# An expert's relu split over two engines in a fused recurrent and mixture-of-experts stage

## What was changed

The relu of the second half (`f = 1`) moves from ScalarE to VectorE, as one instruction that adds the bias column and takes the maximum with zero. On VectorE it stands after the slot's `ahead` steps and before `add_expert` of the unit before. The semaphore that counted both halves becomes one for each half; TensorE waits for each half's own count before it overwrites that half's bank, and for both before the second product.

```diff
-        hidden_out = pool.sem("hidden_out")
+        hidden_out = [pool.sem(f"hidden_out{f}") for f in range(FS)]
...
                 if u >= 1:
-                    pe.wait_ge(hidden_out, u * 2 + (f - 1))
+                    pe.wait_ge(hidden_out[f], u)
...
                 if tiles[0] == 0:
-                    pe.wait_ge(hidden_out, u * 2 + 2)
+                    for f in range(FS):
+                        pe.wait_ge(hidden_out[f], u + 1)
                     if u >= 2:
                         pe.wait_ge(y_added, (u - 1) * T)
...
-                    for f in range(FS):
-                        act.wait_ge(hidden_run, u * 2 + (f + 1))
-                        if f == 0 and u >= 2:
-                            act.wait_ge(y_run, u - 1)
-                        act.activation(hidden[e % 2][f][:, :], hidden_ps[f][:, :], ACT.Relu,
-                                       bias=b1_col[:, e * FS + f:e * FS + f + 1]).then_inc(hidden_out, 1)
+                    act.wait_ge(hidden_run, u * 2 + 1)
+                    if u >= 2:
+                        act.wait_ge(y_run, u - 1)
+                    act.activation(hidden[e % 2][0][:, :], hidden_ps[0][:, :], ACT.Relu,
+                                   bias=b1_col[:, e * FS:e * FS + 1]).then_inc(hidden_out[0], 1)
...
             for s in range(SLOTS):
                 for p, k in steps(s):
                     ahead(p, k)
-                if has_unit(s - LEAD - 1):
-                    add_expert(s - LEAD - 1)
+                u = s - LEAD
+                if has_unit(u):
+                    e = u % E
+                    dve.wait_ge(hidden_run, u * 2 + 2)
+                    if u >= 2:
+                        dve.wait_ge(y_run, u - 1)
+                    dve.tensor_scalar(hidden[e % 2][1][:, :], hidden_ps[1][:, :], b1_col[:, e * FS + 1:e * FS + 2], 0.0,
+                                      ALU.add, ALU.max).then_inc(hidden_out[1], 1)
+                if has_unit(u - 1):
+                    add_expert(u - 1)
                 for p, k in steps(s):
                     behind(p, k)
```

## What the kernel has to compute

```python
h = jax.nn.relu(jnp.einsum('bsh,ehf->bsef', x, w1) + b1)      # E = 8, H = 128, F = 256
expert_out = jnp.einsum('bsef,efh->bseh', h, w2) + b2
return jnp.einsum('bseh,bse->bsh', expert_out, weights)       # weights: softmax of the best 2, else 0
```

## Where the time went without the edit

| what | before |
|---|---|
| median of 3 runs | 3000.04 us (2999.3 to 3001.55) |
| the profiled execution's own time | 3005.27 us |
| its span in the profile | 3003.5 us |
| experts' relu on ScalarE, first and last start | 2385.6 and 2996.9 us, 256 times |
| TensorE busy from 2400 to 2500 us | 97.56 of 100 us |
| VectorE busy in the same stretch | 56.35 of 100 us |
| ScalarE busy in the same stretch | 66.87 of 100 us |
| GpSimd busy in the same stretch | 11.74 of 100 us |
| granted TensorE clock in the same stretch | 1.00 |

### Profiler output for the unedited kernel

One profiled execution on the slowest core, in us unless ns is written; L12 is line 12 of the kernel. 1 busy time (PEld: TensorE's weight loads), 2 busy tenths in 40 slices (PEclk: granted clock), 3 DMA queues, 4 the chain that ended last, 5 costly groups with the idle time before them and its releaser, 6 DMA issues. The chain is left out here.

```text
span 3003.5 us, 60555 instructions
## 1 busy us (share of the span) xinstructions
PE 2900.8 (97%) x19562; PEld 2247.1 (75%) x19562; DVE 2208.2 (74%) x7475; ACT 2102.7 (70%) x6241; POOL 1680.9 (56%) x2754
## 2 busy tenths in 40 slices
PE   5999999999999999999999999999998699999999
PEld 4777777777777777777777777777776377777778
DVE  4788888888877888888788888877886455555554
ACT  3777777777777777777777777777775466666664
POOL 4778787666766666667666666766666101111000
PEclk9999999999999999999999999999999799999999
DMA  2000000000000000000000000000001000000000
GB/s 63 8 9 9 9 9 7 1 1 22 1 2 1 1 2 1 22 2 1 1 2 1 1 1 1 1 2 1 2 1 29 1 8 8 8 4 8 8 8 12
DMA packets 23129, 21.16 MB, mean 7 GB/s; under 512 B 3754, under 2 KB 19746, under 8 KB 22818
## 3 DMA queue, kind: packets, MB, share of 16 engines
q1 hardware_dynamic: 20770, 13.10, 1.5%
q0 software_dynamic: 2048, 4.20, 0.9%
HBM read 13.09 MB, written 4.19 MB: 6 GB/s over the span
## 5 line engine op out<-in xcount | busy, mean ns | idle before, releaser
L437 POOL TENSOR_SCALAR lay_probs<-lay_probs,lay_inverse 128x256 f32<-128x256 f32 (+1 forms) x2048 | 883.4, 450 | 641.0 <-DVE lay_inverse L699 624.7
L890 ACT ACTIVATE lay_probs<-lay_probs,lay_least 128x256 f32<-128x256 f32 (+1 forms) x2048 | 903.4, 442 | 455.5 <-DVE lay_least L690 455.5
L690 DVE CUSTOM_DVE_ANT_0 lay_probs<-lay_ps_unit,lay_mask 128x256 f32<-128x256 f32 (+1 forms) x2048 | 589.5, 353 | 55.9 <-PE lay_ps_unit L497 55.2
L709 DVE COPY lay_probsT<-lay_ps_unit 128x512 f32<-128x512 f32 x512 | 350.5, 685 | 108.8 <-PE lay_ps_unit L522 107.5
L497 PEld LDWEIGHTS lay_ps_unit<-lay_K,lay_Q 64*128 64x128 f32 x4096 | 333.7, 187 | 122.0 <-issue 92.0
L497 PE MATMUL lay_ps_unit<-lay_K,lay_Q 64*128 64x256 f32 (+1 forms) x4096 | 409.1, 337 | 2.8 <-DVE lay_probsT L709 1.0
L890 ACT ACTIVATION_READ_ACCUMULATOR lay_probs<-lay_probs,lay_least 128x1 f32 x2048 | 382.4, 187 | 0.0
L409 POOL TENSOR_TENSOR lay_O_lo<-lay_O,lay_O_hi 128x512 fp32r<-128x512 f32 x256 | 330.2, 1290 | 0.7 <-ACT lay_O_hi L910 0.7
L427 POOL TENSOR_TENSOR lay_hidden_lo<-lay_hidden,lay_hidden_hi 128x512 fp32r<-128x512 f32 x256 | 323.6, 1285 | 7.5 <-ACT lay_hidden_hi L883 7.5
L541 PE MATMUL lay_ps_head<-lay_probsT,lay_V 128*64 128x256 f32 x2048 | 321.0, 392 | 0.9 <-DVE lay_probsT L709 0.9
L1305 PEld LDWEIGHTS fus_ps_y<-all_expert_w,fus_hidden 128*128 128x128 f32 x2048 | 266.5, 191 | 20.5
(11 more groups left out here) (271 smaller groups left out, 6374.4 us busy)
## 6 DMA issues: line engine op xcount, KB each, us to landing
out<-fus_total SPq DMA_DIRECT2D x16, 256.0 KB, 2.2
first_raw<-in_L_tok_W SPq DMA_DIRECT2D x8, 256.0 KB, 4.9
first_raw_q<-in_L_tok_Wq SPq DMA_DIRECT2D x4, 256.0 KB, 2.7
first_raw_k<-in_L_tok_Wk SPq DMA_DIRECT2D x4, 256.0 KB, 3.0
first_raw_v<-in_L_tok_Wv SPq DMA_DIRECT2D x4, 256.0 KB, 3.8
first_raw_o<-in_L_tok_Wo SPq DMA_DIRECT2D x4, 256.0 KB, 4.6
all_expert_w<-in_L_ffn_w SPq DMA_DIRECT2D x1, 1024.0 KB, 5.3
all_expert_w<-in_L_ffn_w SPq DMA_DIRECT2D x8, 128.0 KB, 4.7
```

The costliest lines, as they stand in the source:

```text
L437: gp.tensor_scalar(probs[k % 2][:, a:b], probs[k % 2][:, a:b], inverse[k % 2][:, q:q + 1], 1.0, ALU.mult, ALU.mult)\
L690: dve.tensor_tensor_reduce(out=probs[k % 2][:, a:b], in0=unit_ps[k % 2][h][:, own:own + width], in1=mask[:, 2 * P - width:2 * P], scale=SC ...
L709: dve.tensor_copy(probsT[k % 2][:, 0:4 * P], unit_ps[k % 2][0][:, :]).then_inc(turned_out[0], 1)
L890: act.activation(own, own, ACT.Exp, bias=least[k % 2][:, q:q + 1], scale=-1.0, accum_out=sums[k % 2][:, q:q + 1]).then_inc(exped, 1)
```

## Forecast, written ahead of the run

TensorE, busy about 97.6 of each 100 us from 2385 us on, was taken to set the pace. Waits of 1.4 and 0.2 us less 0.1 gave 1.5 us a pair, 21 us over about 14 pairs: 3021 us, range 3006 to 3032.

## Timing with the edit

The kernel now needs 0.84% more time.

| what | before | after |
|---|---|---|
| median of 4 runs each | 3000.13 us (2999.3 to 3001.55) | 3025.97 us (3025.38 to 3026.24) |
| ratio, with its 95% interval | 1 | 1.0084 (1.0071 to 1.0096) |
| span of the profiled execution | 3003.5 us | 3023.6 us |
| first expert's first matmul, to the end of the span | 619.2 us (from 2384.35) | 645.5 us (from 2378.12) |

The change is 25.8 us slower. The spans differ by only 20.1 us because the profiled execution of before reached the experts 6.2 us later; counted from the first expert's first matmul, the traces differ by 26.3 us, which agrees with the medians.

What follows compares the result with a forecast made beforehand.

Steps and rivals of the forecast that it cites:

- TensorE's old wait for the first half's relu: TensorE's wait for ScalarE's first-half relu, 15.9 us in 13 waits, about 1.2 us once per pair, was expected to remain.
- A new delay of 1.4 us behind x_lo: VectorE finishes x_lo before the relu, so TensorE starts the second product at 2737.2 instead of 2735.79: a 1.4 us wait.
- 0.2 us behind x1: In another slot the relu follows x1 on VectorE, so the product starts near 2717.0 instead of 2716.80: 0.2 us.
- About 0.1 us gained from a shorter ScalarE queue: ScalarE, without the second half's relu, runs a little earlier, giving back perhaps 0.1 us a pair.
- VectorE reaches the relu in time in all other slots: Outside two slots of the eight in a pair, VectorE was estimated to reach the relu before TensorE needs it.
- The sum of 21 us: The new waits less ScalarE's gain: 1.5 us a pair over about 14 pairs of full overlap, 21 us slower.
- The way to the other side: Shorter ScalarE queue ends its 15.9 us of waits; TensorE no longer arrives ahead of VectorE: about 2986 us; faster 0.07.

## Afterwards

### Why the prediction was right, and where its sum was short

The forecast was slower, 3021 us in a range of 3006 to 3032; the kernel took 3025.97 us, 25.8 us more than before. **The main cause is one wait a pair of sequences: VectorE reaches the seventh expert's relu only after it has computed x_lo (the subtraction that makes the low part of the next pair's expert input), and TensorE stands idle for 1.43 us before that expert's second product.** With that one relu in eight on VectorE, and the rest on ScalarE, 19.6 of the 25.8 us remained; with all relus on VectorE but x_lo moved to GpSimd, nothing remained (3000.68 us against 3001.0, ratio 0.9999 with an interval of 0.9989 to 1.0008). So the longer instruction (0.75 us against 0.69 on ScalarE), the load of all 128 relus and the split counts, all still there in that kernel, cost nothing that its time shows once x_lo is out of VectorE's way.

Point by point:

- *TensorE's old wait for the first half's relu, 1.2 us a pair, stays.* Right: 15.9 us in 13 waits before, 15.8 in 13 after. The half that moved away was not the one TensorE waited for.
- *A new delay of 1.4 us behind x_lo.* Right: with only that relu moved, TensorE went on behind the product 1.40 us later in each of 14 pairs (1.15 us of it shows as idle time).
- *0.2 us behind x1, a multiplication in the norm of a later pair.* Right: 0.21 us.
- *About 0.1 us gained from a shorter ScalarE queue.* The size was off: 0.23 us, behind ScalarE's work on the recurrent layer's input. And it was not kept: TensorE comes to the product behind x_lo 0.23 us sooner and then waits for VectorE that much longer. The delay behind x_lo was 1.67 us in the change (1.43 us of it idle), and 1.40 us with the gain away. So a pair lost 1.63 us instead of the 1.5 in the sum.
- *VectorE reaches the relu in time in all other slots.* This held in the change, but only because TensorE was already late. With the relu put ahead of x_lo, or that one relu left on ScalarE, the kernel still took 3008.14 and 3007.97 us: the eighth expert's relu behind the routing chain and the step before the output projection then ran late, by 0.24 and 0.26 us a pair. In that stretch, some 12 us of a pair's 40, VectorE's instructions stood back to back already before the change, though it was 56% busy on average.
- *The sum of 21 us, 1.5 us in each of 14 pairs.* It fell short by two terms. The 1.63 us a pair just told add 1.8 us; the other 3.2 us are a term that the sum left out, **TensorE's granted clock.** After the wait it fell from 1.00 to 0.74 over one stretch of 5 us in two of 14 pairs, and cost 1.6 us each time. It did so in the same two pairs in both traces of the changed kernel. With the relu done twice the wait was 2.21 us and the clock fell in 8 of 14 pairs; with a wait of 1.15 to 1.2 us (one relu moved) it fell in none of them in the traced execution. Together, 14 x 1.63 + 3.2 = 26.0 us. That the forecast came as near as 5 us is in part luck: nothing in its sum held the falls to two pairs. The Trainium skill, *TensorE: Matmul & The Clock Gate*, "HAM oscillation — how this bites in real kernels", describes waits in a loop after which the array starts the next tile at half clock. The matmuls here agree (eight products in 1.90 us instead of 1.05), but the waits there are about 3 to 5 us and slow every tile; here the fall came after 1.43 us, and in two pairs of 14.
- *The way to the other side, ScalarE's waits ending with its shorter queue.* It did not happen; ScalarE's relu there still stands behind a table load (1.28 us) and the exponentials of a norm (1.15 us), which the change does not touch.

Part of the time of x_lo, ahead of the relu, looks like a wait itself. x_lo takes 0.68 us in the last pair, where GpSimd does not compute state_s (the product of the recurrent state with a sine table), and 1.76 us in the others, where it starts while state_s runs and ends 0.55 us after it. With the relu put ahead of x_lo, x_lo took 1.11 us and again ended 0.55 us after state_s, so that relu cost less than its length. The rows of x_lo (minimum/median/maximum ns) in the changed kernel, and with the relu put first:

```profile
L1554 DVE TENSOR_TENSOR fus_x_lo<-fus_X,fus_x_hi x16: 681/1765/1772, 2373.2 to 2984.3; 128x512 fp32r<-128x512 f32 x16
...
L1554 DVE TENSOR_TENSOR fus_x_lo<-fus_X,fus_x_hi x16: 681/1111/1748, 2373.9 to 2967.3; 128x512 fp32r<-128x512 f32 x16
```

The Trainium skill, *SBUF — State Buffer*, "Who interferes with whom", says that a VectorE instruction with two SBUF inputs contends with a GpSimd instruction that reads SBUF, and that one with at most one, outside the modes that use both port pairs, does not; the trace agrees for x_lo, which has two, and for the relu, which reads PSUM and took 0.74 us beside state_s. That the port alone makes the difference was not tried by itself.

### What to carry to other kernels

Before moving work to an engine that is half idle on average, go through its program order slot by slot and find what would stand ahead of the moved instruction in the fullest one; with the instruction of that one slot in eight moved alone, 19.6 of the 25.8 us were lost here. A consumer that waits for two engines waits for the later of the two every time, and what it gains from the earlier one can be given back, as the 0.23 us were here. If the engine must take the work, first move something else out of that full stretch, preferably an instruction that is stretched there: with x_lo on GpSimd the kernel took 3000.68 us, against 3001.0 before. Moving the one relu alone out of the way was not enough: the next one in the stretch was then late, and 7 us stayed.

### What the runs showed of the hardware that was not expected

- After a wait of 1.43 us in an otherwise busy TensorE its granted clock fell in two pairs of 14, the same two in both traces; after 2.21 us in 8 of 14; after 1.15 to 1.2 us in none of 14. Each fall cost 1.6 us beyond the wait. Which pairs are hit is not explained.
- x_lo, a subtraction of 128x512 elements with both inputs in SBUF, took 0.68 us alone and 1.76 us when GpSimd was at work on state_s when it started; on GpSimd, behind state_s, it took 1.28 us.
